# The sum of the softmax in two steps: GpSimd adds two half-rows, VectorE sums the half that is left

### Which function is being tuned?

```python
scores = jnp.einsum('bhqd,bhkd->bhqk', q, k) / jnp.sqrt(jnp.asarray(D, x.dtype))
attn = jax.nn.softmax(scores, axis=-1)
out = jnp.einsum('bhqk,bhkd->bhqd', attn, v)
```

### What was edited?

For tiles 0 to 9 of layer 0 and tiles 8 to 15 of layer 1, GpSimd adds the exponentials of main keys 32 to 63 to those of main keys 0 to 31 and writes them to a new buffer `hs`, in two operations of 256 columns, one for each half of the heads. It does so in the slot of the exponentials, between building values and building the next keys. VectorE then sums 512 columns of `hs` instead of 1024 columns of `pr`. That sum moves from the end of the slot into the next slot, behind both maxima, with the short total, the reciprocal and the subtractions behind it. In layer 0 the short total of these tiles moves from between the two maxima to behind the second. The other 14 tiles stay as they were.

```diff
+        hs = sb("hs", [P, 2, MAIN // 2])
+        half_ready = sem("half_ready")
+        HALVED = (range(0, 10), range(8, B))
...
+            def halved(b):
+                return b in HALVED[layer]
+
+            def halves_done(b):
+                return 2 * (sum(len(r) for r in HALVED[:layer]) + sum(1 for i in HALVED[layer] if i <= b))
+
+            def hs_part(u, half):
+                return hs[:, u, :].rearrange("p (g h k) -> p g h k", g=RG, h=HG)[:, RG // 2 * half:RG // 2 * half + RG // 2]
...
+                    if stage(t, 1) and halved(t - 1):
+                        v = 1 - u
+                        for half in range(2):
+                            pool.wait_ge(exp_done, 3 * (t - 1) + 2 + half)
+                            if half == 0 and halved(t - 3):
+                                pool.wait_ge(part_sum, 2 * (t - 2))
+                            both = parts(v)[1 + half]
+                            pool.tensor_tensor(hs_part(v, half), both[:, :, :, 0:KM // 2], both[:, :, :, KM // 2:KM],
+                                               ALU.add).then_inc(half_ready, 1)
                     if stage(t, 1) and stage(t, -1):
                         pool.wait_ge(scored, 2 * t)
                         build_keys(pool, g + u, 1 - u)
...
+                def main_sum(v, t, part):
+                    dve.tensor_reduce(smm[:, v, :].rearrange("p (g h) -> p g h", g=RG), part, AX.X,
+                                      ALU.add).then_inc(part_sum, 1)
+
+                def halves_sum(u, t):
+                    if halved(t - 2):
+                        dve.wait_ge(half_ready, halves_done(t - 2))
+                        main_sum(u, t, hs[:, u, :].rearrange("p (g h k) -> p g h k", g=RG, h=HG))
...
-                    if stage(t, 2) and layer == 0:
+                    if stage(t, 2) and layer == 0 and not halved(t - 2):
...
                     if stage(t, 1):
                         max_half(t, v, 1)
-                    if stage(t, 2) and layer == 1:
-
+                    if stage(t, 2) and (layer == 1 or halved(t - 2)):
+
+                        halves_sum(u, t)
                         dve.wait_ge(part_sum, 2 * (t - 1))
                         dve.tensor_tensor(sm[:, u, :], smm[:, u, :], smr[:, u, :], ALU.add).then_inc(sum_ready, 1)
...
-                    if stage(t, 1):
+                    if stage(t, 1) and not halved(t - 1):
                         dve.wait_ge(exp_done, 3 * t)
-                        dve.tensor_reduce(smm[:, v, :].rearrange("p (g h) -> p g h", g=RG), pr_main(v), AX.X,
-                                          ALU.add).then_inc(part_sum, 1)
+                        main_sum(v, t, pr_main(v))
```

### Where does the old version spend its time?

One profiled execution on the slowest core, in us unless ns is written; L12 is line 12 of the kernel. 1 busy time (PEld: TensorE's weight loads), 2 busy tenths in 40 slices (PEclk: granted clock), 3 DMA queues, 4 the chain that ended last, 5 costly groups with the idle time before them and its releaser, 6 DMA issues.

```text
span 383.2 us, 7895 instructions
## 1 busy us (share of the span) xinstructions
PE 305.7 (80%) x2264; PEld 211.9 (55%) x2264; DVE 288.8 (75%) x873; ACT 208.2 (54%) x552; POOL 185.6 (48%) x335
## 2 busy tenths in 40 slices
PE   4997899887987957299999988759768859988684
PEld 3685455454654735177777766536545635555231
DVE  1496789989899894257644466749999999998585
ACT  3644588756576533044455544447556648876451
POOL 6215745533586744724600646244787745555200
PEclk9999599969699686589999999957687678998699
DMA  4870696000000000122322434100110000000002
GB/s 112 229 209 3 274 426 277 0 2 3 0 23 21 22 19 25 61 78 84 105 77 70 115 103 111 54 28 15 30 27 15 15 3 0 3 2 0 2 28 82
DMA packets 29334, 26.36 MB, mean 69 GB/s; under 512 B 5540, under 2 KB 27501, under 8 KB 28781
## 3 DMA queue, kind: packets, MB, share of 16 engines
q1 hardware_dynamic: 27245, 21.66, 17.5%
q0 software_dynamic: 2048, 4.20, 3.8%
HBM read 10.38 MB, written 15.47 MB: 67 GB/s over the span
## 4 chain that ended last, share of the span: by engine, by line
DVE 38%; PE 35%; ACT 8%; issue 8%; DMA 1%; POOL 1%; SPq 0%; DVEq 0%; ACTq 0%; POOLq 0%
DVE pr L480 8%; DVE mx L446 6%; DVE smm L499 6%; PE scores_ps L365 5%; PE scores_ps L1384 4%; PE bank L303 4%; ACT pr L427 4%; PE bank L1366 3%; DVE xs L1504 3%; PE bank L1368 2%; PE bank L1367 2%; PE bank L1375 2%; PE bank L1649 1%; ACT pT L391 1%; PE bank L324 1%
## 5 line engine op out<-in xcount | busy, mean ns | idle before, releaser
L427 ACT ACTIVATE pr<-pr 128x512 f32<-128x512 f32 (+1 forms) x96 | 50.9, 551 | 24.8 <-DVE pr L480 24.6
L303 PE MATMUL bank<-ident,pr 128*128 128x128 f32 x320 | 62.2, 325 | 0.6
L391 ACT COPY pT<-bank 128x512 f32<-128x512 f32 (+1 forms) x96 | 47.9, 516 | 17.8 <-PE bank L303 16.3
L446 DVE TENSOR_REDUCE mx<-scores_ps 128x8 f32<-128x616 f32 x64 | 49.2, 791 | 6.9 <-PE scores_ps L365 6.9
L365 PE MATMUL scores_ps<-kbd,work 32*128 32x308 f32 x256 | 38.8, 573 | 18.2 <-DVE pr L480 17.3
L303 PEld LDWEIGHTS bank<-ident,pr 128*128 128x128 f32 x320 | 46.3, 169 | 6.9 <-ACT work L418 4.8
L480 DVE TENSOR_TENSOR pr<-scores_ps,mx 128x512 f32<-128x512 f32 (+1 forms) x96 | 49.6, 572 | 0.1
L1462 POOL DMA_INDIRECT back<-expert_outs,back_of x32 | 31.1, 971 | 34.7 <-DMA expert_outs<-ob 26.3
L1417 DVE TENSOR_TENSOR yb<-sgb,bank 128x256 f32<-128x256 f32 x46 | 19.3, 419 | 31.2 <-ACT sgb L1396 31.1
L499 DVE TENSOR_REDUCE smm<-pr 128x16 f32<-128x1024 f32 x32 | 38.9, 1217 | 3.4 <-ACT pr L427 2.7
L352 PE MATMUL bank<-pT,vbd 128*32 128x128 f32 x768 | 39.9, 313 | 0.8 <-ACT pT L391 0.8
(11 more groups left out here) (215 smaller groups left out, 658.3 us busy)
## 6 DMA issues: line engine op xcount, KB each, us to landing
expert_rows<-back SPq DMA_DIRECT2D x4, 2048.0 KB, 14.4
xblk<-expert_rows SPq DMA_DIRECT2D x46, 64.0 KB, 1.8
expert_outs<-ob SPq DMA_DIRECT2D x46, 64.0 KB
w_sb<-in_L_ffn_w_dram SPq DMA_DIRECT2D x4, 512.0 KB, 5.8
xs<-in_x_dram SPq DMA_DIRECT2D x4, 256.0 KB, 3.5
w_sb<-in_L_ffn_w_dram SPq DMA_DIRECT2D x4, 256.0 KB, 6.9
out_dram<-xs SPq DMA_DIRECT2D x4, 256.0 KB, 2.3
expert_rows<-back SPq DMA_DIRECT2D x2, 448.0 KB, 16.4
```

The source lines that it names most:

```text
L303: mm = pe.transpose(ps[:, c0 + P * i:c0 + P * i + P], pr[:, u, P * c:P * c + P], ident[:])
L391: act.copy(pT[:, 4 * P * n:4 * P * n + P * len(chunks)], ps[:, c0:c0 + P * len(chunks)]).then_inc(pT_ready, 1)
L427: act.activation(part, part, ACT.Exp, scale=SCALE).then_inc(exp_done, 1)
L446: dve.tensor_reduce(max_parts(v)[1 + half], sc[:, RG // 2 * half:RG // 2 * half + RG // 2], AX.X, ALU.max).then_inc(max_ready, 1)
```

### How long did it take before?

| What | Value |
|---|---|
| Time, median of 3 runs | 384.31 us (383.68 to 385.25) |
| The profiled execution: its time, its span | 384.94 us, 383.2 us |
| VectorE (DVE) busy, whole span | 288.8 us (75%) |
| TensorE (PE) busy, whole span | 305.7 us (80%) |
| ScalarE (ACT) busy, whole span | 208.2 us (54%) |
| GpSimd (POOL) busy, whole span | 185.6 us (48%) |
| VectorE busy between 60 and 100 us (layer 0's attention) | 37.96 of 40 us |
| VectorE busy between 290 and 340 us (layer 1's attention) | 46.98 of 50 us |
| The 1024-column sum, all 32 | 38.9 us, 1217 ns each |

### Faster or slower?

The kernel now needs 1.3% more time.

The changed kernel took 389.28 us (median of 10 runs, 388.28 to 391.07) beside 384.62 us for the kernel before on the same chip (median of 10). The ratio is 1.0134, with a 95% interval of 1.0109 to 1.0158: 1.3% slower.

A forecast was written before the change was run, and what follows sets the result against it. VectorE, without idle time in both attentions, was taken as the bound: 0.46 us saved less 0.2 us given back left 0.25 us a tile, 4.5 us for 18, less a third about 3.3 us; 381.0 us predicted, between 378.0 and 385.4.

The forecast's parts named there:

- A third off its 4.5 us: Whole kernel: deduction for TensorE and ScalarE setting part of the pace and the last tile's serial steps; about 3.3 us gained.
- VectorE sets the pace, and its sum would shrink by 0.46 us a tile: Both attentions: VectorE has no idle time; its sum falls from 1.14 us to 0.68 us for 512 columns.
- GpSimd would have its halves in time: Halved tile's slot: both additions, at most 0.70 us each, done by 67.0 us, before VectorE's maxima end about 67.1 us.
- The way to a slower kernel that the prediction named: GpSimd adds late, VectorE waits behind the maxima: 0.2 us lost a tile, about 388 us; slower by over 0.5%: chance 0.12.
- 0.2 us a tile for the total and the reciprocal in series, 0.25 us left: Behind the sum: short total (188 ns) and reciprocal (242 ns) in series give back 0.2 us of the 0.46 us saved.
- 0.25 us is left for each tile, 4.5 us for 18: All 18 halved tiles: each gains a net 0.25 us of VectorE time, 4.5 us together before a third is taken off.
- The building of keys, moved back: GpSimd, behind the additions: building the next keys moves back about 1.3 us, but they are needed only a slot later.

### Why was the prediction wrong?

It said 381.0 us, 3.3 us faster; the change is 4.7 us slower (389.28 beside 384.62). (A third off its 4.5 us leaves 3.0 and not 3.3 us, so its own sum gives 381.3 us; that isn't what failed.) A halved tile is one whose 1024-column sum is split in two steps, and a slot is the step of the pipeline from one tile to the next.

*VectorE sets the pace, and its sum would shrink by 0.46 us a tile.* Right: the 512-column sum took 0.68 us, the sums together 9.7 us less over the kernel.

*GpSimd would have its halves in time.* Right: two additions took 1.41 us, as long as the two maxima under which they ran, and VectorE waited for them for 2.5 us in all, at the first and the last halved tile. The way to a slower kernel that the prediction named, VectorE standing still behind the maxima, is not what happened at the other tiles; that its 388 us came close is chance.

*0.2 us a tile for the total and the reciprocal in series, 0.25 us left.* The size was about right in quiet slots: 0.13 us gained in layer 0 (4.97 beside 5.10 us), 0.25 us on average over the five steps from tile 8 to tile 13 of layer 1. With only the eleven tiles halved whose slots have no such extra work in them, the kernel took 382.62 us beside 383.15, a ratio of 0.998 (0.9955 to 1.0005).

*The step that failed: "0.25 us is left for each tile, 4.5 us for 18".* It took one slot for all 18, and VectorE's other operations for as long as before, whatever GpSimd does meanwhile: that cost stands in the sum at nothing. The building of keys, moved back, was asked only whether the keys come in time, not what it would run beside. **The main cause of the loss is that GpSimd's additions, and the building of keys behind them, now run at the same time as VectorE's short operations on SBUF tensors, and hold them up.** At three places the eight operations that join the statistics (means and variances of four or twelve finished tiles) took 1.04, 1.04 and 1.13 us before and 2.54, 2.54 and 3.03 us after, 4.89 us more; at two of them the four row normalisations behind, which prepare the router's input, took 2.32 and 2.56 us beside 1.85 and 1.11 us. The three slots lost 4.93 us.

When GpSimd was made to wait for the statistics at these three places, with all 18 tiles halved and the order of VectorE's work the same, the statistics took 1.05, 1.05 and 1.13 us again and the ratio to the kernel before fell from 1.0134 to 1.0038, so some 70% of the loss went with one wait. It didn't go evenly: the first and the third slot, 9.54 and 7.63 us in the change, fell to 7.29 and 5.77 us, but the second stayed at 10.53 beside 10.59 us, since VectorE then waited for TensorE in the freed time and its row normalisations still took 2.56 us. The additions are enough for a loss of this size: with them put in and the long sum left where it was, the kernel took 388.64 us beside 383.15, although the statistics and the normalisations account for only 3.8 us there.

The long sum had been useful in an unseen way: it is not held up (1217 ns on average with the additions beside it and without), and it covered the time in which GpSimd builds the next keys. With the sum moved and no additions at all, the statistics met the building of keys and took 1.8 us more, and the kernel took 386.32 us beside 383.15; how much of that is due to the order of the sums, and how much to a lower TensorE clock in one slot, was not separated.

The trace of before showed the effect, and the prediction passed it by: in layer 1 the short total took 0.16 us in one slot (at 311.93 us) and 0.39 us in the next (at 316.86 us), where GpSimd's residual ran beside it from 316.76 to 317.21 us; it ended at 317.25 us. In the timeline of before:

```profile
311.93 0.16 DVE L470 TENSOR_TENSOR sm<-smm,smr 128x16 f32<-128x16 f32 x1
...
316.76 0.45 POOL L279 TENSOR_TENSOR xs<-xs,work 128x128 f32<-128x128 f32 x1
316.86 0.39 DVE L470 TENSOR_TENSOR sm<-smm,smr 128x16 f32<-128x16 f32 x1
```

The Trainium skill, "SBUF — State Buffer", section "Who interferes with whom", says that VectorE's second read port and GpSimd's port are the same one, that whichever engine has it keeps it for a whole instruction, and that a VectorE operation needs it when it has two inputs in SBUF (against a GpSimd operation that reads SBUF) or is one of the kinds, `tensor_scalar` among them, that can run in a two-port mode. The runs agree. Against additions a two-tensor operation on four columns took 0.64 us; against fills, which read nothing and were put in place of the additions, 0.16 us; the `tensor_scalar` behind it took 0.97 us against a fill. The reductions (790 ns for the maxima, 791 before) and the subtractions with one operand in PSUM (568 ns, 572 before) were not held up.

What is left once GpSimd waits, 0.38%, is less sure; three places were read from traces and not undone one at a time. One is the order. Where the router's matmuls come between two slots, VectorE waits ahead of the maxima in any case. The timeline of after, in the slot from tile 8 to tile 9 of layer 0, shows 1.35 us of idle time between two operations:

```profile
91.71 0.28 DVE L475 BATCH_NORM_STATS2 bns<-xs 128x6 f32<-128x128 f32 x1
93.34 0.19 DVE L1130 COPY lg<-scores_ps 128x32 f32<-128x32 f32 x1 [1.35 <-PE scores_ps L1029]
```

Before, the long sum filled this time and 0.17 us of idle was left; now the sum stands behind the maxima, on the path. The two steps, to tiles 8 and 9, took 0.39 and 0.79 us longer, at the same granted clock of 1.00 as before, and the same with GpSimd waiting for the statistics. Another place is the end of layer 1: the timeline of GpSimd in after shows the additions of the last tile ahead of the inverse standard deviations (`rstd`) and the residual that the last stage waits for.

```profile
353.93 1.42 POOL L311 TENSOR_TENSOR hs<-pr 128x256 f32<-128x256 f32 x2 [1.72 <-ACT pr L449]
355.29 0.41 POOL L275 TENSOR_TENSOR rx<-rc,tg 128x128 f32<-128x128 f32 x1
355.64 2.00 POOL L123 TENSOR_TENSOR rstd<-veps,neg_half 128x4 f32<-128x4 f32 x2
```

From the last 208-column sum to the end it took 34.16 us (353.64 to 387.8) beside 33.26 before (349.94 to 383.2). The first normalisation of the last stage came 5.29 us after that sum beside 4.23 before, and 4.24 us in the kernel with eleven halved tiles, which sums the last tile in one step. The third is the four row normalisations in the step to tile 10, 2.56 us beside 1.11, which run into GpSimd's building of values and keys.

### What carries over to other kernels?

Before work is moved to GpSimd, look at what VectorE does at that moment: a reduction or an operation with a PSUM operand runs on, but a small operation on SBUF tensors may last as long as GpSimd's whole operation, whatever its own size, and a chain of them pays several times. Cost such a move slot by slot, not by one typical slot, and ask in each what the engine waits for next: 1.90 us less of statistics gained 1.85 us in one slot, while 1.49 us less gained 0.06 us in another, where VectorE then waited for TensorE. An operation that is to be shortened or moved may have been covering such a meeting, or an idle time, for the ones behind it.

### What did the runs show of the hardware that was not expected?

VectorE held up by GpSimd counts as busy in the profile: its busy time stayed at 288.2 us (288.8 before) with 9.7 us of sums taken away, and rose to 292.9 us with the same VectorE operations in the same order when only GpSimd's additions were put in. The sign to look for is a row with the same shape and a longer mean, such as the four-column operation L105 at 0.69 us beside 0.16. Which operations are held depends on what GpSimd does: fills let the two-tensor operations pass (0.16 us) and held the one with a constant (0.97 us).

A slot whose own operations are not changed can differ between two traces as much as the slots under study, by TensorE's clock. In the step to tile 9 of layer 0, the kernel with eleven halved tiles has the order of before and no additions; it took 8.63 us beside 7.33. TensorE's mean granted clock was 0.60 there, beside 1.00 before (0.5 is the level of 1.2 GHz, 1 that of 2.4 GHz), its 56 matmuls took 8.19 us beside 5.35, and VectorE waited 1.19 us for them beside 0.17.
